# One transformer block on one core: another start, one exponential, an earlier passage into attention, and regrouped attention work

**Profiler page.** One profiled execution on the slowest core, in us unless ns is written; L12 is line 12 of the kernel. 1 busy time (PEld: TensorE's weight loads), 2 busy tenths in 40 slices (PEclk: granted clock), 3 DMA queues, 4 the chain that ended last, 5 costly groups with the idle time before them and its releaser, 6 DMA issues.

```text
span 911.5 us, 25681 instructions
## 1 busy us (share of the span) xinstructions
PE 875.0 (96%) x8466; PEld 628.1 (69%) x8466; DVE 696.8 (76%) x1998; ACT 569.9 (63%) x1071; POOL 444.4 (49%) x504
## 2 busy tenths in 40 slices
PE   1999999999998999999999999999999999999997
PEld 1565566566665777777777777877786777777775
DVE  6888888866667778778777878887778777777774
ACT  1465666555454766666666666666546787787775
POOL 8345343799951121322112222222017888888884
PEclk9999999999999999999999999999999999999999
DMA  8200000000003344343333444444410000000000
GB/s 202 47 0 12 0 0 0 1 0 0 0 0 93 95 117 115 99 108 98 99 99 101 115 115 98 109 115 115 107 35 24 24 23 12 23 23 12 23 23 24
DMA packets 46789, 52.56 MB, mean 58 GB/s; under 512 B 8032, under 2 KB 25952, under 8 KB 46752
## 3 DMA queue, kind: packets, MB, share of 16 engines
q1 hardware_dynamic: 44736, 51.60, 21.7%
q10 hardware_dynamic: 2016, 0.47, 0.3%
HBM read 5.58 MB, written 4.19 MB: 11 GB/s over the span
## 4 chain that ended last, share of the span: by engine, by line
PE 85%; DVE 6%; ACT 4%; issue 2%; POOL 2%; DMA 1%; SPq 1%; POOLq 0%; DVEq 0%; ACTq 0%
PE bank L1512 13%; PE bank L1294 7%; PE bank L1545 6%; PE bank L1296 6%; PE bank L1295 6%; PE bank L1327 6%; PE bank L1523 6%; PE bank L1368 6%; PE bank L1493 4%; PE bank L1428 3%; PE bank L1548 3%; PE bank L1289 3%; PE bank L1424 2%; PE bank L1426 2%; PE bank L1425 2%
## 5 line engine op out<-in xcount | busy, mean ns | idle before, releaser
L1117 DVE TENSOR_TENSOR aw<-bank,causal 128x512 f32<-128x512 f32 x256 | 159.1, 684 | 48.5 <-PE bank L1512 47.5
L1512 PEld LDWEIGHTS bank<-qf,kf 64*128 64x128 f32 x2048 | 123.6, 189 | 19.6 <-issue 6.7
L1512 PE MATMUL bank<-qf,kf 64*128 64x128 f32 x2048 | 135.8, 279 | 1.3 <-DVE kf L1167 1.0
L548 ACT COPY aw<-bank 128x512 f32<-128x512 f32 x128 | 68.8, 590 | 76.2 <-PE bank L1523 76.2
L722 POOL TENSOR_TENSOR anTl<-xnT,anTh 128x512 fp32r<-128x512 f32 x14 | 18.0, 1287 | 192.2 <-ACT anTh L570 192.2
L531 ACT ACTIVATE qf<-bank 128x512 f32<-128x512 f32 x128 | 69.4, 595 | 51.7 <-PE bank L1493 51.6
L703 POOL TENSOR_TENSOR ez<-two,z 128x32 f32<-128x32 f32 x16 | 94.0, 5874 | 8.1 <-DVE z L1080 8.1
L811 POOL TENSOR_TENSOR ez_all<-two,z_all 128x32 f32 x16 | 86.7, 5449 | 1.0 <-DVE z_all L1007 1.0
L1545 PE MATMUL bank<-aw,v_aug 128*32 128x256 f32 x1024 | 80.2, 385 | 0.0
L1327 PE MATMUL bank<-qf,w_clean 128*128 128x512 f32 x128 | 69.7, 629 | 0.0
L1523 PE MATMUL bank<-qf,kf 64*128 64x128 f32 x1024 | 68.1, 272 | 0.0
(11 more groups left out here) (227 smaller groups left out, 2223.2 us busy)
## 6 DMA issues: line engine op xcount, KB each, us to landing
qk_stack<-qk_high SPq DMA_DIRECT2D x128, 128.0 KB, 2.7
qk_stack<-qk_low SPq DMA_DIRECT2D x128, 128.0 KB, 2.7
den<-ctxT SPq DMA_DIRECT2D x32, 128.0 KB, 2.1
ctxv<-ctxT SPq DMA_DIRECT2D x32, 128.0 KB, 2.0
out_x<-x_all SPq DMA_DIRECT2D x16, 256.0 KB, 2.3
x_all<-in_L_attn_x SPq DMA_DIRECT2D x7, 512.0 KB, 7.1
w_clean<-in_L_ffn_W SPq DMA_DIRECT2D x2, 256.0 KB, 3.9
x_all<-in_L_attn_x SPq DMA_DIRECT2D x2, 256.0 KB, 5.9
```

The costliest lines, as they stand in the source:

```text
L548: nc.scalar.copy(aw[g % 2][:, :, e, :, P:S], CROSS_BANK[e][:, :].rearrange("p (b y t) -> p b y t", b=NSEQ, y=2)).then_inc(cross_ready, 1)
L1117: V.tensor_tensor(blocks, DIAG_BANK[b][e][:, :].rearrange("p (y k t) -> p y k t", y=2, k=2), causal[:, :].unsqueeze(1).unsqueeze(1).to_bro ...
L1512: last = mm(DIAG_BANK[b][e][:, at:at + P], k[rows, cols], q[rows, cols], start=True, stop=True)
```

**Old kernel.**

| what | value |
|---|---|
| median of 3 runs | 912.64 us |
| profiled execution, its own time | 913.23 us |
| its span | 911.5 us |
| TensorE matmul busy | 875.0 us (96%) |
| VectorE, ScalarE, GpSimd busy | 696.8, 569.9, 444.4 us |
| granted TensorE clock, whole span | 0.997 |
| a DMA `ctxv<-ctxT`, issue to landing | 2.0 us |
| an attention tile (same instruction at 479.23 and at 503.93 us) | 24.70 us |
| stages | start to 22, clean to 176, perturbed to 290, attention to 685, second feed-forward layer to 911 us |

**Reference program.**

```python
x = x + 0.5 * ffn(layernorm(x))
x = x + attn(layernorm(x))
x = x + 0.5 * ffn(layernorm(x))

# ffn: 8 experts, of which 7 share one perturbed copy of the weights
h = layernorm(x) * ln_gamma + ln_beta
probs = softmax(h @ Wr + br)
y_e = gelu(x @ W1_e + b1_e) @ W2_e + b2_e       # clean, perturbed
out = probs[0] * y_clean + sum(probs[1:]) * y_perturbed
# perturbed: the largest 5% of |w| are scaled by 0.2, the smallest 5% by 1.8
# (thresholds from a sort of |w| over the whole matrix)

# attn: 16 heads of 8 channels, 64 random features per head, causal
qp, kp = relu(q @ proj), relu(k @ proj)
aw = (qp @ kp.T) * causal
out = (aw @ v) / (aw.sum(-1) + 1e-6)            # chunked in the reference
return out @ Wout.T + bout
```

**Modification.**

- The token rows of tile 0 are loaded first. Constants that only the attention needs, the ranking of the biases and the transposes of the attention's weights move into the first tiles of the clean pass. In that pass the high part of the transposed rows is copied before the full rows, the first two hidden matmuls need only it, and GpSimd instead of VectorE makes the low part.
- The probabilities of all tiles come from one `Exp` on ScalarE and one set of VectorE operations, where GpSimd raised 2 to a power tile by tile.
- The last three instead of the last two perturbed tiles carry the first attention tile's normalisation, transposition and projections; the four hidden chunks have a bank each.
- In the attention the contexts of two steps run as one burst behind steps 0 and 2, with three `aw` buffers for two, and the side jobs stand in two groups ahead of steps 0 and 2.

Core of the diff (loads and constants shortened):

```diff
 # SyncE
+            sp.dma_start(x[:, 0:SUB, :], x_dram[:, 0:SUB, :]).then_inc(x0_loaded, 16)
             sp.dma_start(w1[0][:, :, :], W1.rearrange("h (c f) -> h c f", c=FC)).then_inc(w1_loaded, 16)
             sp.dma_start(w2[0][:, :, :], W2.rearrange("(c f) h -> f c h", c=FC)).then_inc(w2_loaded, 16)
...
-            sp.dma_start(x[:, 0:SUB, :], x_dram[:, 0:SUB, :]).then_inc(x0_loaded, 16)
...
 # TensorE
-                    mm3(H_BANK[k % 2][:, :], w1h[0][:, k, :], w1l[0][:, k, :]).then_inc(hid_psum, 1)
+                    mm(H_BANK[k % 2][:, :], w1h[0][:, k, :], xnTh[:, :], start=True, stop=False)
+                    mm(H_BANK[k % 2][:, :], w1l[0][:, k, :], xnTh[:, :], start=False, stop=False)
+                    if k == 0:
+                        pe.wait_ge(xnT_split, t + 1)
+                    mm(H_BANK[k % 2][:, :], w1h[0][:, k, :], xnTl[:, :], start=False, stop=True).then_inc(hid_psum, 1)
...
-                pe.wait_ge(xnT_split, t + 1)
+                pe.wait_ge(xnTh_step, t + 1)
...
+                if to_last == 2:
+                    xn_transposed(NT)
+                if to_last == 1:
+                    pe.wait_ge(qk_low_ready, 1)
+                    qk_projected(0, 1)
+                if to_last == 0:
+                    pe.wait_ge(v_ready, 1)
+                    xn_transposed(NT + 1)
                 output(2)
...
-            def context(i, g, par, first):
...
+            def contexts(i, o, par):
+
+                if o == 0:
                     pe.wait_ge(v_ready, i + 1)
...
+                pe.wait_ge(ctxT_ready, SETS * i + o)
+                pe.wait_ge(diag_ready, 4 * (GROUPS * i + 2 * o + 2))
+                pe.wait_ge(cross_ready, 2 * (GROUPS * i + 2 * o + 2))
+                for y in range(2):
+                    for b in range(NSEQ):
...
+            def jobs(i, g, first, second, last):
 
                 if g == 0 and not last:
                     pe.wait_ge(xnT_split, i + NT + 2)
                     pe.wait_ge(qk_low_ready, 2 * (i + 1))
...
+                    qk_projected(i + 1, 0, C_BANK)
+                    pe.wait_ge(xnTh_step, i + NT + 2)
+                    qk_projected(i + 1, 1)
+                if g == 2:
+                    if not last:
+                        pe.wait_ge(diag_ready, 4 * (GROUPS * i + g - 1) + 1)
+                        v_projected(i + 1)
                     if not (first or second):
...
+                        pe.wait_ge(diag_ready, 4 * (GROUPS * i + g - 1) + 2)
+                        projected(i - 2, WOUT_BANK)
                     if not last:
...
+                        pe.wait_ge(qk_low_ready, 2 * (i + 2))
+                        xn_transposed(i + NT + 2)
...
-                    jobs_before(i, g, last)
+                    jobs(i, g, first, second, last)
...
-                    jobs_behind(i, g, first, second, last)
-
-                    if g == 1 and not last:
-                        pe.wait_ge(v_ready, i + 2)
+                    if g == 2:
+                        if not last:
+                            pe.wait_ge(v_ready, i + 2)
+                        if not (first or second):
+                            pe.wait_ge(attn_added, i)
                     scores(i, g, not (last and g == 3))
 
-                    if g > 0:
-                        context(i, g - 1, par, first)
-                    elif not first:
-                        context(i - 1, GROUPS - 1, 1 - par, False)
+                    if g == 2:
+                        contexts(i, 0, par)
+                    elif g == 0 and not first:
+                        if not last:
+                            pe.wait_ge(qk_low_ready, 2 * (i + 1) + 1)
+                        contexts(i - 1, 1, 1 - par)
 # ScalarE, perturbed tile 0
+                    nc.scalar.activation(ez_all[:, :, :], z_all[:, :, :], ACT.Exp, scale=1.0 / LOG2E).then_inc(exp_ready, 1)
 # GpSimd
-            def powers(t):
-                nc.gpsimd.tensor_tensor(ez_all[:, bass.ds(t * SUB, SUB), :], two[:, :, :],
-                                        z_all[:, bass.ds(t * SUB, SUB), :], ALU.pow).then_inc(ez_ready, 1)
 # VectorE, attention
                 for g in range(GROUPS):
-                    if g == 1 and not last:
+                    if g == 0 and not last:
+                        qk_low(i + 1, 0, C_BANK)
+                    if g == 2 and not last:
                         values(i + 1, 1 - par)
+                    if g == 2 and not (first or second):
+                        attn_finished(i - 2, i - 2, WOUT_BANK)
                     if g < 3:
                         key_features(i, g + 1, first)
                     elif not last:
                         key_features(i + 1, 0, False)
                     diag_masked(i, g, first)
-                    if g < 2 and not last:
-                        qk_low(i + 1, g)
-                    if g == 3 and not (first or second):
-                        attn_finished(i - 2, i - 2)
+                    if g == 0 and not last:
+                        qk_low(i + 1, 1)
```

More of the change, by code:

```diff
@@ L191, in macaron_kernel, with ssb @@
             rstd2_all = fsb("rstd2_all", [P, G])
+            esum_all = fsb("esum_all", [P, G])
+            etot_all = fsb("etot_all", [P, G])
+            erec_all = fsb("erec_all", [P, G])
+            prob_all = fsb("prob_all", [P, 2, G])
+            with ExitStack() as search:
+                def ssb(name, shape, dt=F32):
+                    return search.enter_context(nc.sbuf_tensor(name, shape, dt))
+                below = [ssb(f"below{g}", [P, 2, FF], F16) for g in range(2)]
+                compared = ssb("compared", [P, 2, 2, FF], F16)
+                ab1_row = ssb("abs_b1_row", [P, FF])
+                ab2_row = ssb("abs_b2_row", [P, C])
+                mag_w1 = ssb("abs_w1", [P, FF])
+                scaled_w1 = ssb("scaled_w1", [P, FF])
+                proj_copies = ssb("proj_copies", [P, H * M], F32R)
+                mag = [mag_w1, ssb("abs_w2", [P, FF])]
+                scaled = [scaled_w1, ssb("scaled_w2", [P, FF])]
+                tier = ssb("tier", [P, FF])
         w2h = [sb("w2h_clean", [P, FC, P], F32R), sb("w2h_perturbed", [P, FC, P], F32R)]
@@ L197, in macaron_kernel @@
         qk_stack = sb("qk_stack", [P, 2, GROUPS, T], F32R)
-        aw = [sb(f"aw{i}", [P, NSEQ, 2, 2, AW]) for i in range(2)]
+        aw_odd = sb("aw_odd", [P, NSEQ, 2, 2, AW])
+        aw = [sb("aw_zero", [P, NSEQ, 2, 2, AW]), aw_odd, sb("aw_two", [P, NSEQ, 2, 2, AW]), aw_odd]
         ctxT = [sb(f"ctxT{i}", [P, T]) for i in range(2)]
@@ L504, in clean_body, with perturbed_body @@
                 nc.scalar.activation(yT[0][:, :], Y_BANK[0][:, :], ACT.Identity, bias=b2c[0][:, 0:1]).then_inc(y_ready, 1)
[L506 to L515, removed]
+            def perturbed_body(t, first=False, to_last=None):
+                q = FC * (t + NT)
+                gelu(1, q, 0)
+                gelu(1, q, 1)
+                if first:
+                    ytok_keep(NT - 1, PTOK_BANK)
+                gelu(1, q, 2)
+                gelu(1, q, 3)
+                if to_last == 2:
+                    act.wait_ge(xnT_kept, NT)
+                    xnT_copy(NT)
+                if to_last == 1:
+                    qk_high(0, 1)
+                if to_last == 0:
                     xnT_copy(NT + 1)
+                if first:
+                    act.wait_ge(z_all_ready, 1)
+                    nc.scalar.activation(ez_all[:, :, :], z_all[:, :, :], ACT.Exp, scale=1.0 / LOG2E).then_inc(exp_ready, 1)
+                    act.wait_ge(b_ready, 2)
                 act.wait_ge(hid_used, FC * (t + NT + 1))
                 nc.scalar.activation(yT[1][:, :], PY_BANK[:, :], ACT.Identity, bias=b2c[1][:, 0:1]).then_inc(y_ready, 1)
-                if before_last:
-                    qk_high(0, 1, CROSS_BANK[0])
+                if first:
+                    nc.scalar.activation(gelu_warm[:, :], eps_tile[:, 0:1], ACT.Gelu_apprx_tanh)
+                if to_last == 2:
+                    qk_high(0, 0)
             def features(i, g, first):
@@ L545, in cross_copied @@
                     act.wait_ge(cross_psum, 2 * (GROUPS * i + g) + e + 1)
-                    if e == 0 and not (first and g < 2):
-                        act.wait_ge(aw_used, GROUPS * i + g - 1)
-                    nc.scalar.copy(aw[g % 2][:, :, e, :, P:S],
+                    if e == 0 and not first or e == 0 and g == 3:
+                        act.wait_ge(aw_used, SETS * i + AW_FREED[g])
+                    nc.scalar.copy(aw[g][:, :, e, :, P:S],
                                    CROSS_BANK[e][:, :].rearrange("p (b y t) -> p b y t", b=NSEQ, y=2)).then_inc(cross_ready, 1)
@@ L590, in attn_body @@
                         ctx_copy(i, 0, first)
-            act.wait_ge(b_loaded, 16 * N_B)
[L594 to L606, removed]
+            act.wait_ge(const_ready, 1)
+            nc.scalar.activation(gelu_warm[:, :], eps_tile[:, 0:1], ACT.Gelu_apprx_tanh)
+            cnt_copy(0, 0)
```

(135 more changed lines are left out.)

417 lines of the change are left out of this document (193 added, 224 removed).

**After the run.** The kernel now needs 0.73% less time.

The changed kernel took 904.79 us (median of four runs, 904.04 to 908.37) where the kernel before took 912.15 us: a ratio of 0.9927, 95% interval 0.9897 to 0.9956. That is 7.4 us off, where 18.6 us were forecast. The profiled execution is the slowest of the four, with 908.37 us and a span of 906.6 us at a mean granted clock of 0.994 (the other three have 902.3 to 903.2 us at 0.996 to 0.999), so the trace shows only 4.9 us less than the span of 911.5 us before, and how many slow tiles the other executions hold is not known.

A forecast was written before the change was run, and what follows sets the result against it. The prediction took TensorE to bound the kernel almost everywhere. Start, steady tiles, passage and attention summed to 912.6 - 9 - 1 - 4 - 5 = 893.6 us; it predicted 894 us, range 880 to 906.

The forecast's parts named there:

- Start: Before clean tile 0: tokens loaded first and jobs moved behind it bring the first hidden matmul near 12 us; gain 9 us.
- Steady clean and perturbed tiles: Clean and perturbed passes: TensorE-bound, so exponential, subtraction on GpSimd and high rows first change little; 1 us off.
- Passage into attention: Perturbed pass into attention: TensorE works 12.62 of 15 us; earlier tile preparation takes projections off a VectorE chain; 4 us off.
- Attention: Sixteen attention tiles: 8 changes of TensorE work instead of 16, worth up to 2 us per tile, less stalls; 5 us off.
- the two stalls that the forecast named: Attention: scores wait for feature eviction, VectorE's in-order reciprocal for context copies; they return all but 0.3 us per tile.
- The steady size: Attention tile of 24.70 us: saved gaps less new stalls leave a gain of 0.3 us per tile.

**Why the prediction was right in its direction and too high in its gain.**

The kernel became faster, and the main cause is the start: the first hidden matmul runs at 11.62 instead of 22.17 us, because the token rows are loaded first and constants, weight transposes and bias ranking no longer stand ahead of tile 0. With load order, constants and ranking put back as before, the changed kernel took 917.64 us, 0.6% more than the kernel before, where the whole change had taken 0.7% off (904.79 us). The start is thus worth some 12 us, and all else together costs about 5. The forecast was a gain of 18.6 us; the measured one is 7.4 us, and the part that failed is the attention: 5 us off were forecast, and in the trace it became 4.5 us longer, mainly in three tiles of some 27.6 us where 24.4 were expected.

**Start, forecast at 9 us.** Right, and a little small: 11.3 us at the first output matmul. The forecast put the first hidden matmul near 12 us; it came at 11.62. Early loading is only about half of it: with load order, constants and ranking put back, the first hidden matmul came 5.4 us later, and the first output matmul 12.0 us later, as the first count then waited 5.71 us for VectorE's ranking.

**Steady clean and perturbed tiles, forecast at 1 us off.** Small, and on the wrong side: 1.0 us on between tile 0 of the clean pass and tile 1 of the perturbed one. The clean pass became 2.2 us longer and the passage behind it 1.2 us shorter, where TensorE had stood idle for 0.78 and 0.72 us and now has the first hidden matmuls of the perturbed pass to do. The clean tile went from 9.36 to 9.58 us in the mean, as the third hidden matmul waits, mostly for 0.50 us, for a subtraction that takes up to 1.6 us on GpSimd and took 0.80 us on VectorE. Here the step that failed put the subtraction on GpSimd at next to nothing. Handing it back to VectorE did not help: with rankings and other jobs in the same tiles the counts then waited 17.2 us for VectorE, and the kernel took 909.06 us. No run had both the ranking ahead of the pass and the subtraction on VectorE. The perturbed tile stayed at 6.65 us, so taking the power off GpSimd brought no time, as forecast.

**Passage into attention, forecast at 4 us off.** About half of it came. Between perturbed tile 13 and the second features of attention it took 24.74 us before and 25.72 after, but the stretch now holds two projections, 1.57 us in all, that came behind those features before; without them it is 0.6 us shorter. The step that failed took idle time at the passage for time that earlier work would fill. TensorE does the same projections and transposes, one tile sooner, and still waits 0.29 and 1.31 us, where it waited 0.46 and 1.86 us. A gain that the forecast had not named lies just behind: the wait of 1.86 us was followed by a granted clock of 0.50, the wait of 1.31 us was not, which is some 1.5 us more (an estimate from the rows; it falls into the first attention tile).

**Attention, forecast at 5 us off.** It became 4.5 us longer from its second features on, and 6.1 with those two projections set aside. Of the two stalls that the forecast named, one is the cause: a reciprocal on VectorE that waits in order for the DMA moves of a context while the values stand behind it. The other, features that run straight into scores, is hardly new: the weight loads of the scores waited for evicted features for 10.0 us in the attention, and for 9.5 us before. The steady size came out as said, 24.70 to 24.39 us, 0.31 per tile where 0.3 was said, but as the rest of two estimates, so partly by luck. What failed was to take the steady tile for all sixteen. In the third, fourth and fifteenth tile the last move landed 3.6 to 4.0 us after its issue instead of 2.0; VectorE stood for 2.3 to 2.6 us and TensorE for 1.85 to 2.15 us, after which the granted clock fell to 0.50, its lower level of 1.2 GHz, for at least 3.2 us. These tiles took some 27.6 us, 8.1 us more than before in all; by the stretches at 0.50 the clock has some 4.8 us of that (an estimate). The sixteenth tile lost 1.6 us, in two waits of 0.70 us for the output addition and 0.98 us for the masks. The ten steady tiles gained 3.1 us; the first two gained 2.1 us, mainly in this way: a context step of 1.4 us now falls behind the last tile and the 1.5 us of lower clock are gone, against waits of 0.75, 1.17 and 1.03 us where the same stretch held one of 1.00 us.

That the three slow tiles come from the wait in order, and not from a VectorE that is too full, was shown by moving the first reciprocal behind the values: they took 24.88, 24.49 and 23.89 us, although in two of them the last move still landed late, and the kernel took 900.09 us, 4.7 us less than the changed one (6.6 us by the ratios). Most of the steady stall was not given back, as 0.69 us of wait became 0.15 us of tile. Of that wait of the weight loads the matmuls had stood idle for only 0.28 us; the scores still start just behind the output addition, and the reciprocals delay an eviction in the next step.

The Trainium skill, page "TensorEngine Tiling (Array Packing)", section "Key Properties", says that a change of tiling mode drains TensorE. The trace agrees as far as it goes: in a steady tile of the changed kernel weight loads stood idle for 0.17 to 0.20 us ahead of features that follow another kind of work, with nothing shown that they waited for, and not between features and scores, which have the same shape. With half the changes gone, idle time of this sort fell from 9.9 to 3.0 us in four steady tiles (412 to 510 us); 2.8 us of waiting for values and output addition came in their place. As weight loads run beside matmuls, not all of either is time of the tile.

**What to carry to other kernels.**

Where an engine works through a queue in order, an instruction that waits for a DMA must not stand ahead of work that the bottleneck needs next: the price is not the mean latency but its tail, and here each idle stretch of 1.85 to 2.15 us was paid a second time in clock. Forecast such a term by the tile with the least slack, and price first, middle and last tiles apart. Jobs that stand ahead of the first tile were worth their full time here, where TensorE bounds the pass behind it; idle time in a passage is won only in part by moving the same work ahead of it.

**What the runs showed of the hardware that was not expected.**

The moves landed late just where instructions were loaded. DMA queues of the changed kernel, 333 to 341 us (the third tile) and 487 to 493 us (a steady one):

```profile
q8 instruction: 1, 0.02, 1.3%
...
den<-ctxT SPq DMA_DIRECT2D x2, 128.0 KB, 2.9
ctxv<-ctxT SPq DMA_DIRECT2D x2, 128.0 KB, 3.1
```
```profile
den<-ctxT SPq DMA_DIRECT2D x2, 128.0 KB, 2.0
ctxv<-ctxT SPq DMA_DIRECT2D x2, 128.0 KB, 2.0
```

In the three slow tiles one instruction transfer of 0.02 MB fell among the moves, and in the windows read around them their median latency was 2.3 to 3.1 us (2.0 us for one of the two kinds in the fourth tile), the latest 3.7 to 4.0 us. Between 400 and 600 us there was no such transfer, and the latency was 2.0 us. In the third tile the issue of the last move also took 2.04 us instead of 0.60. In the five traces 45 of the 320 moves took over 2.15 us, and every one of these had an instruction transfer in flight beside it; of the other 275 moves 17 had one. That the transfers are the cause was read from the traces and not tried by itself. Which tiles are hit is not fixed: with the start put back the fifteenth tile took 23.88 us, and only the third and fourth were slow (26.59 and 27.88 us).

TensorE's granted clock fell from 1.00 to a mean of 0.70 in the window behind an idle stretch of 1.85 us, and the scores there took 3.37 instead of 2.06 us; the fourth and fifteenth tile show the same behind 1.93 and 2.15 us, and the kernel before behind 1.86 us. Stretches of 1.31 us at the passage and of 1.17 and 1.03 us in the first attention tiles were not followed by a fall, and the steady tile's stall left the clock at 1.00. The Trainium skill, page "TensorE: Matmul & The Clock Gate", section "What's actually happening", says that the clock has two levels, 1.2 and 2.4 GHz, and that activity decides between them; this trace agrees: the granted clock was 1.00 or, behind these idle stretches, 0.50.

The same subtraction of 128x512 values took 0.69 to 0.80 us on VectorE and 1.27 to 1.61 us on GpSimd, while rankings of 0.72 us and a wait of 1.0 us for ScalarE's copies left VectorE no room for it: which engine is better was decided by what else stood in the tile.
